# Attention steps taken in pairs, with products and sums in 32-column strips

**Trace summary.** The page is one execution under the profiler, slowest core; times in us unless marked ns, Lnnn a source line. Parts: engine busy times, 40 slices in busy tenths (PEclk is TensorE's granted clock), DMA queues, the critical chain, the costliest instruction groups (busy, mean ns, idle before and its releaser), DMA issues.

```text
span 1204.9 us, 17116 instructions; the slowest of 8 cores (1201.3 to 1204.9 us)
## 1 busy us (share of the span) xinstructions
PE 1143.7 (95%) x6448; PEld 489.3 (41%) x6470; DVE 703.1 (58%) x999; ACT 656.2 (54%) x815; POOL 115.3 (10%) x185
## 2 busy tenths in 40 slices
PE   3998999999999988999999999999999999999998
PEld 1443333333333322444444444444444444444443
DVE  2359777677678634588874545545544544543343
ACT  3337699998999998354454344344344344342400
POOL 3011134122331230000000000000000000000000
PEclk9999899999999999999999999999999999999999
DMA  9999899976999784567784443443443433332482
GB/s 277 314 323 330 263 310 315 308 243 199 294 320 342 252 291 149 186 168 216 228 206 117 96 115 104 96 122 97 97 122 96 97 96 97 74 102 70 107 161 75
DMA packets 152705, 225.22 MB, mean 187 GB/s; under 512 B 107888, under 2 KB 112112, under 8 KB 137264
## 3 DMA queue, kind: packets, MB, share of 16 engines
q1 hardware_dynamic: 148784, 214.28, 60.7%
q0 software_dynamic: 3840, 9.84, 2.9%
HBM read 148.19 MB, written 46.53 MB: 162 GB/s over the span
## 4 chain that ended last, share of the span: by engine, by line
PE 75%; ACT 10%; DMA 8%; DVE 2%; POOL 2%; issue 1%; POOLq 0%; SPq 0%; DVEq 0%; ACTq 0%
PE sc L868 37%; PE av L932 16%; ACT E L644 7%; PE pj L401 6%; PE pj L787 5%; PE sc L631 4%; DMA ring<-wg 4%; PE av L671 3%; PE su L671 3%; PE sc L932 2%; DMA ring<-xu 2%; POOL swp L74 1%; DMA ring<-wu 1%; ACT Rb L693 1%; DMA swp<-QK 1%; DVE part L497 1%
## 5 line engine op out<-in xcount | busy, mean ns | idle before, releaser
L644 ACT ACTIVATE E<-sc,cst 128x1024 bf16<-128x1024 f32 (+1 forms) x288 | 292.2, 1069 | 32.5 <-PE sc L631 31.6
L878 ACT ACTIVATE sg<-sc,st 128x512 bf16<-128x512 f32 x128 | 87.7, 685 | 305.9 <-PE sc L868 280.5
L868 PE MATMUL sc<-TU,xqT 128*128 128x512 fp8e4 x1024 | 242.0, 379 | 0.0
L868 PE MATMUL sc<-TG,xqT 128*128 128x512 fp8e4 x1024 | 242.0, 379 | 0.0
L932 PE MATMUL av<-TD,hqT 128*128 128x512 fp8e4 x896 | 195.7, 379 | 0.0
L884 DVE TENSOR_TENSOR h<-sc,sg 128x512 f32<-128x512 f32 x128 | 88.2, 689 | 160.2 <-PE sc L868 137.9
L401 PE MATMUL pj<-xT,wqk 128*64 128x512 bf16 (+1 forms) x928 | 142.3, 395 | 19.8 <-DVE xT L354 18.8
L868 PEld LDWEIGHTS sc<-TG,xqT 128*128 128x128 bf16 x1024 | 100.2, 98 | 120.8
L868 PEld LDWEIGHTS sc<-TU,xqT 128*128 128x128 bf16 x1024 | 100.2, 98 | 120.9
L932 PEld LDWEIGHTS av<-TD,hqT 128*128 128x128 bf16 x896 | 87.6, 98 | 105.8
L631 PE MATMUL sc<-QK,QK 64*128 64x512 bf16 (+3 forms) x640 | 110.0, 355 | 21.1 <-ACT E L644 15.0
(11 more groups left out here) (88 smaller groups left out, 921.3 us busy)
## 6 DMA issues: line engine op xcount, KB each, us to landing
ring<-wg SPq DMA_DIRECT2D x28, 1024.0 KB, 19.3
ring<-wu SPq DMA_DIRECT2D x28, 1024.0 KB, 11.4
ring<-wd SPq DMA_DIRECT2D x16, 1024.0 KB, 11.0
dstg<-wd SPq DMA_DIRECT2D x16, 1024.0 KB, 7.0
hqs<-hq SPq DMA_DIRECT2D x64, 256.0 KB, 3.2
ring<-wqk SPq DMA_DIRECT2D x8, 1024.0 KB, 12.6
ring<-xu SPq DMA_DIRECT2D x8, 1024.0 KB, 25.1
swp<-QK POOLq DMA_DIRECT2D x64, 128.0 KB, 8.7
```

Of the source, the lines that this page charges most:

```text
L644: t2 = act.do(lambda e: e.activation(Et[:, :, a:z], out[:, :, a:z], AF.Exp, bias=c_(4), scale=0.125), t, *more)
L868: fn = lambda e, kc=kc, dst=dst, W=W: e.matmul(dst, x_[:, kc, :], W[:, n, kc * 512:(kc + 1) * 512], start=(kc == 0), stop=(kc == 7))
L878: a = act.do(lambda e: e.activation(sg[b], G[b], AF.Silu, scale=col(t, 19)), tm, t_hs[t], sg_free[b])
```

**Timings so far.**

| what | value |
| --- | --- |
| median time | 1205.46 us |
| profiled execution, its own time | 1206.47 us |
| profiled execution, its span (slowest core) | 1204.9 us |
| TensorE (PE) busy | 1143.7 us, 95% |
| ScalarE (ACT) busy | 656.2 us, 54% |
| VectorE (DVE) busy | 703.1 us, 58% |
| ScalarE exponentials `E` | 292.2 us in 288 instructions |
| score, `av` and `su` matmuls | 110.0, 110.7 and 103.0 us busy, 640 each |
| projection matmuls `pj` | 142.3 us busy, 928 |

**Computes.**

```python
def reference(x, w_qkv, w_out, w_gate, w_up, w_down):       # x is (8, 2048, 1024)
    q, k, v = split_heads(x @ w_qkv)                        # 16 heads of 64
    q, k = rope(q), rope(k)
    scores = einsum('bhqd,bhkd->bhqk', q, k) * 64 ** -0.5   # causal
    attn = softmax(where(causal, scores, min))
    x = layernorm(x + merge(attn @ v) @ w_out)
    gate = silu(bitlinear(x, w_gate))                       # act_quant(x) @ weight_quant(w).T
    up = bitlinear(x, w_up)
    return layernorm(x + bitlinear(gate * up, w_down))
```

**Modification.** Two steps are handled in each turn of the loop: two scores, then the products and sums of the two steps before them, then the projections' rounds of both. The products with V are made in strips of 32 columns: half of a head's 64 dimensions (`d`) and every second block of 128 queries (`par`) go to a strip of their own, so that a full step has eight `av` matmuls of 256 instead of two of 512, and four `su` matmuls of 256 instead of two of 512. A block's sums then fill 256 columns of their bank instead of 512, and `Lb` and `Rb` have 256 columns. The sums of a block's first step are made together with the next ones. The first product of a block covers the whole bank, with zeros for the other half of the dimensions. `ao`, the loading of it and the rows of the output weights are permuted to match.

```diff
@@ -170,7 +170,7 @@
         dsc = at("dsc", 64, [128, NT], F32)
         st2 = at("st2", 128, [128, 40], F32)
         st = at("st", 1344, [128, 180], F32)
-        onesb = at("onesb", 2080, [128, 64], BF16)
+        onesb = at("onesb", 2080, [128, 32], BF16)
         O = 2208
 
         o_xT = O
@@ -189,9 +189,10 @@
         QK = [[at("QK", o_QK + (2 * b + w) * 4 * K, [128, S], BF16) for w in range(2)] for b in range(3)]
         cosT = at("cosT", o_cs, [128, S], BF16)
         sinT = at("sinT", o_cs + 4 * K, [128, S], BF16)
-        E = [at("E", o_E + i * 2 * K, [128, 2, 512], BF16) for i in range(5)]
-        Lb = [at("Lb", o_LR + i * 2 * K, [128, 512], F32) for i in range(2)]
-        Rb = [at("Rb", o_LR + (2 + i) * 2 * K, [128, 512], F32) for i in range(2)]
+        EZ = at("E", o_E, [128, 6, 1024], BF16)
+        E = [EZ[:, i, :].rearrange("p (a b) -> p a b", a=2) for i in range(5)]
+        Lb = [at("Lb", o_E + (12 + i) * K, [128, 256], F32) for i in range(2)]
+        Rb = [at("Rb", o_E + (14 + i) * K, [128, 256], F32) for i in range(2)]
         ao = [at("ao", o_ao + i * K, [128, 512], BF16) for i in range(2)]
         wqk = [at("wqk", o_wqk + i * 4 * K, [128, 8, 256], BF16) for i in range(2)]
         swp = [at("swp", o_swp + i * 4 * K, [128, S], BF16) for i in range(2)]
@@ -586,7 +587,7 @@
 
 
         SC = [t.rearrange("p (a b) -> p a b", a=2) for t in SC]
-        LAG = 3
+        LAG = 2
         NE = 5
 
         steps = [(c, j, kc) for c in range(NP) for j in range(4) for kc in range(4 * j + 3)]
@@ -600,6 +601,7 @@
             return [(kc, lo, lo)]
 
         nstep = len(steps)
+        t_zero = pool.do(lambda e: e.memset(EZ[:, 5, :], 0.0), t_tabw, t_tab)
         t_exp = {}
         t_av = {}
         t_E = {}
@@ -655,46 +657,79 @@
             t_E[s] = t2
             return t
 
-        def attend(s):
-            c, j, kc = steps[s]
-            n = 4 * c + j
-            sp_ = kc == 4 * j + 2
-
-            todo_ = [(0, s)] if kc == 0 else [(0, s), (1, s - 1), (1, s)] if kc == 1 else [(0, s), (1, s)]
+        def attend(qs):
+
+            todo_ = [(0, q) for q in qs]
+            sums = late[:] + list(qs)
+            late.clear()
+            if sums and steps[sums[-1]][2] == 0:
+                late.append(sums.pop())
+            todo_ += [(1, q) for q in sums]
             for what, q in todo_:
+                c, j, kc = steps[q]
+                n = 4 * c + j
+                last = kc == 4 * j + 2
                 ps = parts_of(q)
                 for k, lo, at_ in ps:
-                    for hh in range(2):
-                        dst = (AV[n % 2], SU)[what][hh * 64:(hh + 1) * 64, lo:512]
-                        w = (V[:, k, (2 * c + hh) * 64:(2 * c + hh + 1) * 64], onesb)[what]
-                        end = sp_ and q == s and k == ps[-1][0]
-                        fn = lambda e, hh=hh, w=w, dst=dst, q=q, k=k, lo=lo, at_=at_, end=end: e.matmul(
-                            dst, w, E[q % NE][:, hh, at_:at_ + 512 - lo], start=k == 0, stop=end)
+
+                    strips = []
+                    for d in (range(2) if what == 0 else (0,)):
+                        for par in range(2):
+                            bs = [b for b in (par, par + 2) if b * 128 >= lo]
+                            strips += [(d, par, hh, bs) for hh in range(2) if bs]
+                    for i, (d, par, hh, bs) in enumerate(strips):
+                        r = 32 * (2 * par + hh)
+                        O = AV[n % 2][r:r + 32, d * 256:(d + 1) * 256] if what == 0 else SU[r:r + 32, 0:256]
+                        src_ = E[q % NE][:, hh, :]
+                        if len(bs) == 2:
+                            O = O.rearrange("p (b i) -> p b i", b=2)
+                            src_ = src_.rearrange("p (b o i) -> p b o i", b=2, o=2)[:, :, par, :]
+                            assert at_ == lo
+                        else:
+                            O = O[:, 128 * (bs[0] // 2):128 * (bs[0] // 2) + 128]
+                            a = bs[0] * 128 - lo + at_
+                            src_ = src_[:, a:a + 128]
+                        if k == 0 and what == 0 and d == 0:
+
+                            z = q % NE
+                            O = AV[n % 2][r:r + 32, :].rearrange("p (d b i) -> p d b i", d=2, b=2)
+                            src_ = EZ[:, z:6:5 - z, hh * 512:(hh + 1) * 512].rearrange(
+                                "p d (b o i) -> p d b o i", b=2, o=2)[:, :, :, par, :]
+                        v = (2 * c + hh) * 64 + d * 32
+                        w = (V[:, k, v:v + 32], onesb)[what]
+                        end = k == 4 * j + 2 + par and (d == 1 or what == 1)
+                        fn = lambda e, w=w, O=O, src_=src_, k=k, d=d, end=end: e.matmul(
+                            O, w, src_, start=k == 0 and d == 0, stop=end)
                         toks = []
-                        if what == 0 and hh == 0:
-                            toks = [t_E[s], t_V[(k, c // 4)], t_onb]
+                        if what == 0 and i == 0:
+                            toks = [t_E[q], t_V[(k, c // 4)], t_onb, t_zero]
                             if k == 0:
                                 toks += [av_free[n % 2]]
-                        if what == 1 and hh == 0 and k == 0:
+                        if what == 1 and i == 0 and k == 0:
                             toks = [su_free]
-                        if what == 1 and hh == 1 and k == ps[-1][0]:
+                        if what == 1 and i == len(strips) - 1 and k == ps[-1][0]:
                             t_av[q] = pe.do(fn)
                         else:
                             pe.quiet(fn, *toks)
-            if sp_:
-                finish_block(c, j, n, t_av[s])
+                if what == 1 and last:
+                    finish_block(c, j, n, t_av[q])
+
+        late = []
 
         def finish_block(c, j, n, t):
             nonlocal su_free
             p = n % 2
             more = [t_tabw] if n < 2 else []
-            e1 = act.do(lambda e: e.activation(Lb[p], SU, AF.Ln), t, *more)
+            e1 = act.do(lambda e: e.activation(Lb[p], SU[:, 0:256], AF.Ln), t, *more)
             su_free = e1
             e2 = act.do(lambda e: e.activation(Rb[p], Lb[p], AF.Exp, scale=-1.0), e1, r_free[p])
 
             def norm():
                 o = ao[p]
-                n2 = dve.do(lambda e: e.tensor_tensor(o, AV[p], Rb[p], ALU.mult), e2, ao_last[p], *more)
+                two = lambda ap: ap.rearrange("p (d q) -> p d q", d=2)
+                n2 = dve.do(lambda e: e.tensor_tensor(two(o), two(AV[p]),
+                                                      Rb[p].unsqueeze(1).broadcast_to([128, 2, 256]),
+                                                      ALU.mult), e2, ao_last[p], *more)
                 r_free[p] = n2
                 av_free[p] = n2
 
@@ -721,8 +756,12 @@
 
         def load_tile(t):
             p = t % 2
-            a = sp.dma(s_in[p], aot[p], d_aor.rearrange("c p s -> p c s")[:, :, t * 128:(t + 1) * 128],
-                      aot_free[p], *[ao_tok[(c, t // 4)] for c in range(NP)])
+
+            r, q0 = 64 * (t % 2), t // 4 * 512 + t % 4 // 2 * 128
+            for d in range(2):
+                a = sp.dma(s_in[p], aot[p][64 * d:64 * d + 64], d_aor.rearrange("c p s -> p c s")[
+                    r:r + 64, :, q0 + 256 * d:q0 + 256 * d + 128],
+                           aot_free[p], *[ao_tok[(c, t // 4)] for c in range(NP)])
             b = sp.dma(s_in[2 + p], xt[p], d_x[t * 128:(t + 1) * 128, :], xt_free[p])
             t_in[t] = (a, b)
 
@@ -1053,8 +1092,7 @@
                 later(n + 5, lambda: xtrans(0))
                 later(n + 5, lambda: norm1(1, "early"))
 
-        skip = -1
-        for s in range(nstep + LAG):
+        for s in range(0, nstep + LAG, 2):
             if s < nstep:
                 c, j, kc = steps[s]
                 if j == 0 and kc == 0:
@@ -1064,28 +1102,27 @@
                         tick()
                     if c > 0:
                         qk_free[(c - 1) % 3] = t_lastsc
-                t_lastsc = scores(s)
-                nfill += 2.7 if c == 0 else 1.78
+                scores(s)
+                t_lastsc = scores(s + 1)
+            attend([q for q in (s - 2, s - 1) if 0 <= q < nstep])
+            if s < nstep:
+
+                nfill += 5.4 if c == 0 else 3.56
                 while fill and nfill >= 1:
-                    if s == skip:
-
-                        break
                     nfill -= 1
                     fill.pop(0)()
                     if len(fill) % 8 == 0:
-                        skip = s + 1
                         break
                 if len(fill) % 8 == 0:
                     run_thr()
-            if s >= LAG:
-                attend(s - LAG)
-            tick()
-            if c >= NP - 2:
-                last_pair(s)
-            bgdone += bgrate
-            while seq and bgdone >= 1:
-                bgdone -= 1
-                bg_item()
```

(11 more changed lines are left out.)

**Effect.** New time over old: 0.9984, so close to no change.

The kernel after takes 1204.84 us (median), the kernel before 1206.85 us in the same series: a ratio of 0.9984 with a 95% interval of 0.9978 to 0.9990. That is 0.16% faster, a real but tiny gain, where 1195 us was forecast.

A forecast was written before the change was run, and what follows sets the result against it. In attention ScalarE and TensorE were taken as nearly full, with ScalarE setting the pace and TensorE's savings only slack. 1205 us less 15 us of ScalarE work plus 5 us of stalls gave 1195 us, range 1174 to 1238 us.

The forecast's parts named there:

- New stalls: Attention loop: products directly behind exponential and 0.62 us mask, and two score buffers, cost 5 us net.
- ScalarE's 15 us: Lb and Rb, 256 columns fewer: 0.23 us saved each, 15 us for the 64, nearly all on ScalarE's path.
- Four strips abreast: TensorE in attention: products cost what they did, sums half, 3.6 us less per head pair; only gives slack.
- The strongest way to the other side: Strip matmuls issued too slowly, 51 against 46.5 us per head pair: 1241 us; slower by over 2% given 0.22.
- the 29 us forecast for the sums: TensorE in attention: halved sums save 29 us in all, off ScalarE's path.
- Changes of array shape: TensorE in attention: about one change in four goes, at 0.1 us each; off ScalarE's path, only slack.

The follow-up runs named there:

- the pairs alone: Kernel before in turns of two steps, products right behind the scores, projections last, products and sums still in 64 columns: 1206.42 us, ratio 0.9999 (0.9988 to 1.0010).

**Why the prediction was wrong.**

ScalarE's gain in work was forecast nearly rightly, and its share in the time wrongly: 1195 us was predicted, with 15 us off ScalarE's path and only 5 us of new stalls; 1204.84 us was measured, against 1206.85 us before.

**The main cause.** The time that the change frees on both engines comes back as waits, nearly all of it on the slowest core, since in attention ScalarE, TensorE and GpSimd hold each other up, and neither ScalarE nor TensorE is full after the change. From the first exponential to the last, in the profiled executions, ScalarE worked 335.5 instead of 349.5 us as the mean of the 8 cores, 14.0 us less, but stood idle for 42.3 instead of 35.6 us, so that about half of the saving was lost there. On the slowest core, which the metric takes, it worked 12.9 us less and stood idle for 12.1 us more, so that this stretch took 385.4 instead of 386.2 us. The waits behind it, between 90 and 500 us and as means of the cores: ScalarE's waits for scores fell from 30.6 to 26.2 us, but it came to wait 12.4 us for finished projection groups; TensorE's waits for exponentials rose from 15.6 to 26.3 us, its waits for masks from 5.8 to 13.0 us, and its idle with nothing to wait for from 0.1 to 5.6 us. With GpSimd's masks left out of the changed kernel, nothing else touched, it took 1195.32 us, 9.5 us less; the kernel before wasn't run without masks, so how much of this is new isn't shown.

**New stalls ("I put these stalls at 5 us net").** This is the step that failed. The prediction saw that the second step's products stand directly behind its exponential and mask, and that two score buffers leave little room, and then priced it without a sum. ScalarE's idle in attention grew by 6.7 us on the mean core and by 12.1 us on the slowest. The order of the work in a turn isn't to blame by itself: with the projections put between scores and products, the copies' wait fell from 12.4 to 1.6 us, but that for the logarithm of the sums rose from 2.3 to 9.7 us and that for scores from 26.2 to 30.8 us; the kernel took 1204.31 us, the same.

**ScalarE's 15 us ("nearly all on ScalarE's path").** The size was nearly right: logarithm and exponential of the sums take 0.21 us less each, 13.5 us for the 64, against 0.23 us and 15 us forecast. Counting it whole was the other side of the same error. I took a share of 92% busy for a path. Most of the other 8% was time in which ScalarE waited for scores, and this waiting grows when ScalarE's work shrinks and TensorE's turn doesn't. With the strips alone, one step at a time, ScalarE worked 11.3 us less from the first exponential to the last, its waits for scores rose from 30.6 to 35.7 us, and the kernel took 1206.34 us, ratio 1.0001 to the kernel before.

**Four strips abreast ("the products cost what they did and the sums half").** Right. Sixteen products of 256 columns start in 0.45 us. The strongest way to the other side, four strips in 0.21 us instead of 0.107 us, didn't come to pass. TensorE's busy time fell by 25.4 us. That is less than the 29 us forecast for the sums and some 14 us for the changes of shape (one in each of 144 turns, at 0.1 us), but a busy time in which matmuls overlap isn't a clean measure of either.

**Changes of array shape.** The prediction counted "about one change of array shape in four" as gone. Right for the change as a whole, but only because it takes two steps per turn. One step at a time the strips add a third change per step, between 64-column projections and 32-column products: 0.34 us from one to the other instead of 0.24 us, and TensorE was busy 185.25 of 190 us instead of 179.92 us. Each half of the change alone gave nothing that the ratio shows (1.0001 for the strips, 0.9999 for the pairs), both together 0.9984; the mean core gained 1.7, 0.3 and 3.4 us. That hints that the halves help each other, but the intervals of the pairs alone and of the whole touch, so it isn't shown. The Trainium skill, "TensorEngine Tiling (Array Packing)", section Key Properties, states that changing the tiling mode drains TensorE; the trace agrees as far as it shows about 0.1 us more from start to start at each change.

**Not in the prediction: the supply of TensorE's instructions.** It named the number of strip matmuls only as a matter of their rate within the array. The kernel after has 2368 more matmuls, and as many more weight loads. In attention TensorE stands still for 2.6 to 9.5 us per core with nothing that it waits for (the profile calls this "issue"), against 0 to 0.5 us before. Cutting the unchanged kernel's products and sums into more pieces, with the same columns and the same order of steps, took 1209.88 us, ratio 1.0034 (1.0019 to 1.0049), with 4 us more on the mean core and 0.6 to 3.6 us of such stalls. Cutting the projections into 32 columns as well took 1220.68 us one step at a time and 1223.69 us two by two, with 20.7 to 32.0 and 17.7 to 23.7 us of such stalls. What a stall looks like, profiled core of the kernel after, TensorE's timeline and the windows around it:

```profile
252.98 0.51 PE L701 MATMUL av<-E,V 128*32 128x512 bf16 x8
257.19 0.40 PE L701 MATMUL av<-E,V 128*32 128x128 bf16 x7 [3.70 <-issue]
```

```profile
250.00:254.00 4.00, 3.47 (x58) 1.64 (x57) 2.54 (x2) 3.85 (x8) 3.34 (x7) 1.00 0.85 219
254.00:258.00 4.00, 0.81 (x20) 0.49 (x21) 3.42 (x3) 1.09 (x2) 0.63 (x1) 1.00 1.01 339
258.00:262.00 4.00, 4.00 (x42) 1.73 (x40) 0.00 (x0) 2.98 (x5) 0.00 (x0) 0.57 1.03 280
```

For 3.70 us TensorE has no instruction, in the middle of a group of products, while the DMA engines are full (share 1.01). ScalarE idles with it (1.09 us busy of 4). Right behind it the granted clock is 0.57 for 4 us, that is, mostly 1.2 instead of 2.4 GHz. So such a stall can cost more than its own length: 0.43 of 4 us of clock are 1.7 us more (an estimate from these rows).

That it is the supply of instructions, the traces show by their places. In the kernel after, the 8 cores have 61 such stalls between 90 and 500 us, 44.9 us in all. Counted along all of TensorE's instructions in the trace, those of its sequencer among them, 55 of the 61 stand at the same place of a cycle of 256 instructions (to within a few, core by core), and behind each of these 55 work goes on 0.9 to 1.7 us after a packet of 16384 bytes of the queue marked as instruction has landed. They hold 43.6 of the 44.9 us. With the strips one step at a time and the projections in 32 columns too, it is 179 of 182 stalls.

**Clock and slowest core.** The mean granted clock in the timed executions is 0.9915 after, 0.9948 before. On the profiled core, attention after the first head pair (150 to 420 us) had full clock throughout before; after, stretches fell to 0.94 (150 to 180, 240 to 270 and 330 to 360 us). Idle pieces of TensorE stand before these: the stall above, one of 1.70 us at 166 us, and waits for masks of 0.78 and 0.95 us in the 3 us before 330 us. The stalls differ from core to core (2.6 us on the fastest core, 9.5 us on the slowest), and the spans lie further apart (1192.6 to 1204.0 us after, 1201.3 to 1204.9 us before). The slowest core counts, so the mean core's 3.4 us become 2 us. That the stalls make the spread is read from these traces and wasn't tested by a run.

**What stays open.** How the 9.5 us of the masks split between the products' waiting and other effects of GpSimd's work wasn't taken apart. Why the packets of instructions come late wasn't shown by a run: a full DMA system stands beside most of the stalls in the traces, and no more is known. How many of the lost microseconds fall to these stalls and how many to the waits between the engines wasn't separated either.

**What to carry to other kernels.**

Two engines that are each some 92 to 95% busy in one stretch may wait for each other, and then work saved on either can be worth little: here 14.0 us less work for ScalarE and 25.4 us for TensorE gave 2 us. Price a change there by the length of the loop between them (score, exponential, mask, product, buffer), and see what stands directly behind what, before counting busy time. Cutting matmuls finer for a better shape had two prices here beside the columns: 0.1 us at each change of array shape, and instructions that come too late; count both per microsecond of work. With one result per core and the slowest core as the metric, also look at what a change does to the spread.

**What the runs showed of the hardware.**

Four 32-column strips with different moving data run abreast as fast as one (0.11 us from start to start of one group of four matmuls of 256 columns to the next), so the array wasn't the limit, and a change between 64-column and 32-column shape costs about 0.1 us.

TensorE can run out of instructions in code without a branch. The queue marked as instruction moved 54 packets of 0.88 MB before and 72 of 1.18 MB after, 16.4 KB each:

```profile
q8 instruction: 72, 1.18, 0.4%
```

These are TensorE's: its trace holds 13781 instructions before and 18518 after, those of its sequencer among them, and both give 54 and 72 blocks of 256. In the stretch from 240 to 300 us the kernel after issues 794 + 798 matmuls and weight loads, 27 in a microsecond, so TensorE uses up a block in about 10 us; before it was 466 + 466, about 16 us a block. The stalls recur at a fixed place in this cycle of 256. In the one shown above, the queue moved nothing from 244 to 254 us, and its next packet came between 254 and 256 us, with TensorE at work again at 257.19 us. The Trainium skill, "Runtime: NRT & Kernel Launch", section Instruction fetch mechanics, has it that instruction memory is refilled in blocks of 16 KiB, 256 instructions, over DMA queues of the sequencers' own; size and number agree with the trace. The same section says that the fetch is hidden behind the pace of issue; here that doesn't hold, with up to 3.70 us in one piece, and with 20.7 to 32.0 us per core where the projections were cut to 32 columns too, one step at a time.
